# Block factors and split inputs brought by DMAs, GpSimd's order changed, and small constants held in PSUM, in a cross-attention and FFN kernel

## The diff under test

The TensorE transposes of the inputs are replaced: ScalarE and GpSimd split the block in SBUF (`split_h`, `split_l`, laid on `gy`), and two DMA transposes bring it to the tile's inputs. The matmul with `spread` and VectorE's copy of its result are replaced by four DMAs per block. In GpSimd's order, the split comes at the head of a quad, the second half of the FFN's rounding (over 1024 elements) goes one slot later, and `ln_power` two slots later. The mask `diag_of` and VectorE's group maxima, exponents and tops are kept in the bank `bank_t`, which is free in the turns. The first turn keeps some paths of its own.

```diff
         x_ring = sb("x_ring", [P, RING * DIM], F32)
-        c_in = sb("c_in", [P, 2, DIM], F32)
-        xn = sb("xn", [P, 2, DIM], F32)
+        inputs = sb("inputs", [P, 2, 2 * DIM], F32)
+        xn, c_in = inputs[:, :, 0:DIM], inputs[:, :, DIM:2 * DIM]
         y_out = sb("y_out", [P, 2, DIM], F32)
...
         gy = sb("gy", [P, 2 * DIM], F32)
+        split_h, split_l = (gy[:, i * DIM:(i + 1) * DIM].bitcast(F16) for i in range(2))
         ssq, ms, rms = sb("ssq", [P, 2], F32), sb("ms", [P, 2], F32), sb("rms", [P, 2], F32)
...
         h_in = sb("h_in", [P, DIM], BF16)
-        h_amax, h_expo, h_add, h_top = (sb(n, [P, DIM // GROUP], F32) for n in ("h_amax", "h_expo", "h_add", "h_top"))
+        h_add, g_add = sb("h_add", [P, DIM // GROUP], F32), sb("g_add", [P, FF // GROUP], F32)
+        diag_bank = bank_t[:, 0:SEQ]
+        h_amax, h_expo, h_top = (bank_t[:, SEQ + i * (DIM // GROUP):SEQ + (i + 1) * (DIM // GROUP)] for i in range(3))
+        g_amax, g_expo, g_top = (bank_t[:, 2 * SEQ + i * (FF // GROUP):2 * SEQ + (i + 1) * (FF // GROUP)] for i in range(3))
         h_tmp = ln_out
...
         up, act_out, g_q, g_T = (ff_area[:, i * FF:(i + 1) * FF] for i in range(4))
-        g_amax, g_expo, g_add, g_top = (sb(n, [P, FF // GROUP], F32) for n in ("g_amax", "g_expo", "g_add", "g_top"))
         down = sb("down", [P, DIM], BF16)
...
+        def spread_count(b):
+            return 64 * (b.value - BLOCKS + 1)
+        def turned_count(b):
+            return 16 * (b.value - BLOCKS + 1)
+        def gram_slot(turn, u):
+            return 2 if turn.first == 0 and u == 0 else QUAD * u + 1
         def norm(b, u):
...
             return norm_of(k, b.first, u)
+        def both_inputs(b, u):
+            return k["inputs"][:, u % 2, :]
...
+                def spread_factors(b, block_turn, u):
+                    if b.exists(n_blocks) and b.first >= BLOCKS:
+                        need(sp, fb_done, b, n_blocks)
+                        for i in range(2):
+                            at = (block_turn.value % 2) * TILE + u * P + i * SEQ
+                            for half in range(2):
+                                sp.dma_start(factors[half * SEQ:(half + 1) * SEQ, at:at + SEQ],
+                                             f_block[i * SEQ:(i + 1) * SEQ, :]).then_inc(f_spread, 16)
+                def turn_inputs(b, block_turn, u):
+                    if b.exists(n_blocks):
+                        if block_turn.first >= 2:
+                            sp.wait_ge(k_mm, HEADS * (block_turn.value - 1))
+                        for dst, src, ready, done in zip(inputs_of(block_turn.first), (split_h, split_l), (xc_hi, xc_lo), (xh_turned, xl_turned)):
+                            need(sp, ready, b, n_blocks)
+                            sp.dma_start_transpose(dst[:, u, :, :], src[:]).then_inc(done, 16)
                 def turn_mid(b):
...
                     for u in range(BLOCKS):
+                        spread_factors(*block_of(turn, u, 3))
+                        turn_inputs(*block_of(turn, u, 4))
                         turn_probs(at_tile(turn, 8, 2 * u - 1))
...
                         if j == 0:
-                            need(pe, xc_lo, at_tile(turn, BLOCKS, BLOCKS - 1), n_blocks)
+                            if turn.first == 0:
+                                pe.wait_ge(xc_lo, BLOCKS)
+                            else:
+                                pe.wait_ge(xh_turned, turned_count(at_tile(turn, BLOCKS, BLOCKS - 1)))
+                                pe.wait_ge(xl_turned, turned_count(at_tile(turn, BLOCKS, BLOCKS - 1)))
                         project(product_bank(j, "q"), wq_h, wq_l, j, 0, turn.first).then_inc(q_mm, 1)
...
-                def turn_inputs(b, u, bank_p=bank_prep):
+                def gram_block(b, u, bank_p=bank_prep):
...
                         return
-                    need(pe, xn_done, b, n_blocks)
-                    pe.wait_ge(c_loaded[u], quarter_count(b, u))
+                    if b.first < BLOCKS:
+                        need(pe, xc_lo, b, n_blocks)
+                        pe.wait_ge(gram_lo, 2 * len(GRAM_PARTS))
+                    else:
+                        pe.wait_ge(xh_turned, turned_count(b))
+                        pe.wait_ge(xl_turned, turned_count(b))
                     if b.first > BLOCKS:
-                        need(pe, fs_done, b + -1, n_blocks)
-                    for i in range(2 * KC):
-                        src = (norm, context)[i // KC](b, u)
-                        mm = pe.transpose(bank_p[:, i * P:(i + 1) * P], src[:, (i % KC) * P:(i % KC + 1) * P], ident[:])
-                    mm.then_inc(xc_mm, 1)
-                def gram_block(b, u, bank_p=bank_prep):
-                    if not b.exists(n_blocks):
-                        return
-                    need(pe, xc_lo, b, n_blocks)
-                    if b.first < BLOCKS:
-                        pe.wait_ge(gram_lo, 2 * len(GRAM_PARTS))
+                        need(pe, fb_done, b + -1, n_blocks)
                     if b.first == BLOCKS - 1:
...
-                def spread_factors(b, bank_p=bank_prep):
-                    if b.exists(n_blocks):
-                        need(pe, fb_done, b, n_blocks)
-                        for i in range(2):
-                            mm = pe.matmul(bank_p[:, i * SEQ:(i + 1) * SEQ], spread[:, i, :], f_block[:],
-                                           start=True, stop=True)
-                        mm.then_inc(fs_mm, 1)
                 def ff_turn_in(b):
...
                         q_project(turn, n, j)
-                        if late_slot(turn, j) == 1:
-                            turn_inputs(Item(BLOCKS), 0)
                         head_scores(n + -1, at_tile(turn, 8, (j - 1) // 2), (j - 1) % 2)
-                        if s == 0 and late_slot(turn, j) != 0:
-                            spread_factors(ahead + -1)
                         if late_slot(turn, j) == 2:
...
                         out_block(n + -8, at_tile(turn, HEADS, QUAD * u - 5), product_bank(j, "o"), (u - 2) % 4, s)
-                        if s == 0 and late_slot(turn, j) != 0:
-                            turn_inputs(ahead, u)
                         if s == 0:
                             ff_up(fresh + -1, 0)
+                        if j == gram_slot(turn, u):
+                            gram_block(ahead, u)
                         if s == 1:
-                            gram_block(ahead, u)
                             ff_up(fresh + -1, 1)
...
                                            ACT.Identity, bias=vecs[:, j:j + 1]).then_inc(q_hi, 1)
-                        if late_slot(turn, j) == 1:
-                            inputs_high(turn, Item(BLOCKS), 0)
+                        if s == 0 and late_slot(turn, j) != 0:
+                            inputs_high(block_of(turn, u, 4)[0], u)
                         b = fresh + -1
...
                             act.activation(v_h[:, u % 2, s, :], product_bank(j, "v")[:], ACT.Identity).then_inc(v_hi, 1)
+                            if late_slot(turn, j) == 1:
+                                inputs_high(Item(BLOCKS), 0)
                             need(act, k_mm, n, n_heads)
...
                             act.activation(dst, bank_ff[:].bitcast(BF16), ACT.Identity).then_inc(w_out, 1)
-                        if s == 0 and late_slot(turn, j) != 0:
-                            inputs_high(turn, block_of(turn, u, 4)[0], u)
                         if turn.first == n_tiles - 1 and j == 11:
...
-                def inputs_high(turn, b, u, bank_p=bank_prep):
+                def inputs_high(b, u):
                     if b.exists(n_blocks):
-                        need(act, xc_mm, b, n_blocks)
-                        act.activation(inputs_of(b.first // BLOCKS)[0][:, u, :, :].rearrange("p s t -> p (s t)"), bank_p[:],
-                                       ACT.Identity).then_inc(xc_hi, 1)
+                        need(act, xn_done, b, n_blocks)
+                        act.wait_ge(c_loaded[u], quarter_count(b, u))
+                        if b.first > BLOCKS:
+                            act.wait_ge(xh_turned, turned_count(b + -1))
+                            need(act, gy_step, b + -1, n_blocks, GY_STEPS, 3)
+                        else:
+                            act.wait_ge(gy_step, 3 * BLOCKS)
+                        act.activation(split_h[:], both_inputs(b, u), ACT.Identity).then_inc(xc_hi, 1)
...
+                def inputs_low(b, u):
+                    if b.exists(n_blocks):
+                        need(pool, xc_hi, b, n_blocks)
+                        if b.first > BLOCKS:
+                            pool.wait_ge(xl_turned, turned_count(b + -1))
+                        pool.tensor_tensor(split_l[:], both_inputs(b, u), split_h[:], ALU.subtract).then_inc(xc_lo, 1)
                 def inner_norm(b, u):
...
                         ahead, fresh = block_of(turn, u, 4)[0], block_of(turn, u, -5)[0]
```

(84 more changed lines are left out.)

## The computation

```python
q = rms_norm(layernorm(x) @ q_w + q_b, nq_s)          # rms over all 2048 features
k = rms_norm(ctx @ ki_w + ki_b, nki_s)                # the same
v = ctx @ vi_w + vi_b
x = x + softmax(q k^T / sqrt(128)) v @ o_w + o_b      # per sequence and head
# FFN on layernorm(x), in bf16
def mx_quant(x):                                      # groups of 32 features
    amax = jnp.max(jnp.abs(xb), axis=-1, keepdims=True)
    scale = jnp.exp2(jnp.floor(jnp.log2(amax)) - 6)
    return jnp.clip(jnp.round(xb / scale), -128, 127) * scale
x = bf16(layernorm(x)); h = bf16(layernorm(x) * ln_w + ln_b)
h = gelu(bf16(mx_quant(h) @ mx_quant(W1) + b1))
x = x_in + bf16(x + bf16(mx_quant(h) @ mx_quant(W2) + b2))
```

## Where the time went without the edit

| | |
|---|---|
| median of 3 runs | 1106.66 us |
| profiled execution, its own time | 1106.8 us |
| its span | 1105.0 us |
| TensorE (PE) busy | 1038.5 us (94%) |
| VectorE (DVE) busy | 945.6 us (86%) |
| GpSimd (POOL) busy | 645.1 us (58%) |
| ScalarE (ACT) busy | 555.6 us (50%) |
| granted TensorE clock, mean | 0.986 |
| chain that ended last | DVE 36%, POOL 24%, PE 16%, issue 12%, ACT 6% |
| DMA share of 16 engines, mean slice | between 20 and 40% in the middle |

### One profiled run, no edit

How to read it: one execution, slowest core, us unless ns; L and a number is a source line. 1 busy time by engine, 2 the same in 40 slices (tenths; PEclk the granted TensorE clock), 3 DMA queues, 4 the chain that set the end, 5 groups by cost and what they waited for, 6 DMA issues and landing times.

```text
span 1105.0 us, 25389 instructions
## 1 busy us (share of the span) xinstructions
PE 1038.5 (94%) x9903; PEld 698.4 (63%) x9903; DVE 945.6 (86%) x2121; ACT 555.6 (50%) x852; POOL 645.1 (58%) x758
## 2 busy tenths in 40 slices
PE   7877999999999999999999999999999999999575
PEld 6744656666666666666666666666666666656543
DVE  5988887888888988898888988898888988888695
ACT  3543445455555555554555555554555555555244
POOL 3235443456766666666766666666766666665546
PEclk9999999999999999999999999999999999999879
DMA  9324222222323322422323232323232222212200
GB/s 351 123 72 87 35 43 49 49 50 39 49 58 63 59 63 44 63 54 54 53 54 64 58 57 51 63 54 53 54 54 63 49 54 54 52 37 54 43 1 34
DMA packets 182519, 68.02 MB, mean 62 GB/s; under 512 B 163504, under 2 KB 179456, under 8 KB 181888
## 3 DMA queue, kind: packets, MB, share of 16 engines
q1 hardware_dynamic: 182240, 66.35, 28.7%
q10 hardware_dynamic: 160, 0.04, 0.0%
HBM read 22.06 MB, written 4.19 MB: 24 GB/s over the span
## 4 chain that ended last, share of the span: by engine, by line
DVE 36%; POOL 24%; PE 16%; issue 12%; ACT 6%; DMA 0%; POOLq 0%; SPq 0%; DVEq 0%
PE bank L923 6%; POOL scores L1559 5%; POOL g_tmp L742 4%; POOL g_tmp L740 4%; DVE a_l L1965 4%; DVE q_l L1920 3%; PE bank L970 3%; POOL scores L1570 3%; DVE ff_area L1834 3%; PE bank L1005 2%; DVE v_l L1725 2%; DVE h_expo L160 2%; POOL y_out L1521 2%; DVE row_max L1941 2%; DVE k_l L1947 2%
## 5 line engine op out<-in xcount | busy, mean ns | idle before, releaser
L1339 ACT ACTIVATE q_h<-bank,vecs 128x512 f16<-128x512 f32 x128 | 87.7, 685 | 177.8 <-PE bank L923 177.5
L1965 DVE SCALAR_TENSOR_TENSOR a_l<-bank,vecs,a_h 128x512 f16<-128x512 f32 x124 | 92.6, 747 | 64.8 <-ACT a_h L1371 64.8
L1005 PE MATMUL bank<-wo_h,a_h 128*128 128x256 f16 x480 | 130.7, 272 | 3.7 <-issue 1.0
L1005 PE MATMUL bank<-wo_h,a_l 128*128 128x256 f16 x480 | 130.8, 272 | 0.0
L1005 PE MATMUL bank<-wo_l,a_h 128*128 128x256 f16 x480 | 130.7, 272 | 0.0
L1559 POOL TENSOR_TENSOR scores<-scores,row_max 128x512 f32<-128x512 f32 x63 | 65.6, 1042 | 99.4 <-DVE row_max L1941 99.4
L1357 ACT ACTIVATE v_h<-bank 128x512 f16<-128x512 f32 x128 | 74.8, 584 | 74.4 <-PE bank L970 74.4
L988 PE MATMUL bank<-p_T,v_h 128*128 128x128 f16 x1024 | 100.4, 220 | 11.1 <-issue 11.1
L1725 DVE TENSOR_TENSOR v_l<-bank,v_h 128x512 f16<-128x512 f32 x128 | 87.7, 686 | 22.9 <-ACT v_h L1357 22.4
L988 PEld LDWEIGHTS bank<-p_T,v_h 128*128 128x128 f16 x1024 | 83.2, 99 | 34.0 <-issue 12.1
L956 PE MATMUL bank<-k_h,q_h 128*128 128x64 f16 x1024 | 103.0, 193 | 1.2 <-DVE k_l L1947 1.1
(11 more groups left out here) (394 smaller groups left out, 3296.5 us busy)
## 6 DMA issues: line engine op xcount, KB each, us to landing
x_ring<-in_x_dram SPq DMA_DIRECT2D x32, 128.0 KB, 2.5
c_in<-in_ctx_dram SPq DMA_DIRECT2D x30, 128.0 KB, 2.2
out_dram<-y_out SPq DMA_DIRECT2D x27, 128.0 KB, 1.7
raw_k<-in_L_xattn_ki_w_dram SPq DMA_DIRECT2D x4, 512.0 KB, 6.1
raw_q<-in_L_xattn_q_w_dram SPq DMA_DIRECT2D x4, 512.0 KB, 11.1
raw_v<-in_L_xattn_vi_w_dram SPq DMA_DIRECT2D x1, 2048.0 KB, 19.8
x_ring<-in_L_xattn_nq_s_dram SPq DMA_DIRECT2D x1, 1024.0 KB, 10.3
ff_area<-in_L_xattn_nki_s_dram SPq DMA_DIRECT2D x1, 1024.0 KB, 12.6
```

The costliest lines, as they stand in the source:

```text
L1005: mm = pe.matmul(bank_o[:, 0:DIM], a[:, quad % 2, h, s * P:(s + 1) * P], w[:, head * DIM:(head + 1) * DIM], start=h == 0 and i == 0, stop= ...
L1339: act.activation(q_h[:, j % 2, :, half], product_bank(j, "q")[:].rearrange("p (b t) -> p b t", t=SEQ), ACT.Identity, bias=vecs[:, j:j + 1] ...
L1965: dve.scalar_tensor_tensor(a_l[:, (u - 1) % 2, s, :], product_bank(j, "a")[:], value_bias(j), a_h[:, (u - 1) % 2, s, :], ALU.add, ALU.subt ...
```

## Measured

Faster: a run takes 4.0% less time than it did.

The changed kernel takes 1061.69 us (median of 4 runs, 1059.38 to 1063.15) against 1106.24 us before: a ratio of 0.9595, 95% interval 0.9572 to 0.9617, or 44.6 us less.

A forecast was written before the change was run, and what follows sets the result against it. The prediction took TensorE as the bound in the steady turns. 25 us of removed matmuls and at most 11 us of ended waits made 25 to 36 us; it took 31 us off, to 1076 us, range 1065 to 1091 us.

The forecast's parts named there:

- What TensorE loses.: Steady turns: spread matmuls (0.47 us) and input transposes (0.43 us) leave TensorE's stream, 0.90 us per block, 25 us for 28 blocks.
- That all of it lies on the path.: Seven turns: the 25 us of matmuls and transposes taken off TensorE shorten the kernel's time in full.
- TensorE is the bound: its queue is full: Steady turns: TensorE sets the pace, waiting only once, 0.4 us, per quad of about 31 us.
- The stall.: TensorE's 0.4 us wait per quad for v's low part should mostly go, at most 11 us over 28 quads.
- The prediction's two terms: 25 us for work leaving TensorE's stream, and at most 11 us for its wait for v's low part.
- The first turns.: First turn: the new split between v and k on ScalarE may give back 1 to 3 us.
- VectorE's small operations.: Mask (0.92 us) and exponents (0.85 us) wait for GpSimd's SBUF use; a PSUM operand saves 0.6 us each.
- GpSimd's order.: Second rounding moves to a slot where GpSimd waits up to 3.1 us for VectorE, so probabilities come earlier.
- The way to the slower side.: Late DMA transposes stall TensorE at the Gram product, 1.5 us in each of 28 quads: 1124 us; slower: chance 0.08.

## Afterwards

### Why the prediction was right in its direction and wrong in its size

The main cause of the 44.6 us: the kernel before did not run at TensorE's pace but at that of a loop over VectorE, GpSimd and ScalarE, 31.05 us per quad of four heads against the 30.18 us that TensorE's stream needs, and the change shortened both. The relief of the loop alone (GpSimd's order and the small constants in PSUM, TensorE's work untouched) brought 26.7 us. The DMA part alone, which takes the 0.90 us per block off TensorE, brought 6.8 us. On top of the relief it was worth 1079.6 - 1061.7 = 18.0 us, and putting only those matmuls back as idle work cost 23.0 us. The prediction had 25 us for the matmuls and took 6 us, at most 11, for the relief.

The chain of work that ended last in the kernel before goes once round in one quad, from a mask to the next, and no matmul is in it. Some of its pieces (start, duration, engine, tile and line), among them the mask, the 8 exponents and the second rounding (L742), which the relief shortens or moves:

```profile
595.17 0.93 DVE rk_diag L1769
...
597.12 0.86 DVE h_expo L160
...
600.97 0.73 POOL x_ring L1541
...
605.57 1.04 POOL scores L1559
606.61 1.88 POOL g_tmp L740
...
608.56 1.91 POOL g_tmp L742
610.47 1.01 POOL scores L1570
...
612.65 0.69 DVE v_l L1725
...
626.22 0.92 DVE rk_diag L1769
```

**What TensorE loses.** The prediction read 0.47 + 0.43 = 0.90 us per block from distances of starts. Right: with the work put back the quad grew from 29.27 to 30.18 us, 0.91 us. Its 25 us for 28 blocks were too much even beside the relief: of the 18.0 us, the 20 steady quads account for all (603.6 to 585.4 us), and the first eight quads gained nothing (234.5 to 234.7 us); as idle work it did cost 5.4 us there (240.1 us).

**That all of it lies on the path.** Wrong as a statement about the kernel before, though in the steady quads it came true beside the other two parts. The step that failed is "TensorE is the bound: its queue is full". It rested on a full queue (PE was busy 98% of the time from 400 to 900 us) and one short wait. The page's chain of work said otherwise: DVE 36%, POOL 24%, PE 16%. With the DMA part alone the quad was still 30.85 us: TensorE's standstill grew from 0.87 to 1.58 us and ate most of what had been freed. The 0.20 us that did come off are those of VectorE's copy of the factors, which stood in the loop (its way from the 8 exponents to `row_max` fell from 7.68 to 7.49 us); TensorE's 0.90 us did not.

**The stall.** The step that sets the miss in size. The prediction took it as 0.40 us per quad from the list of waits, at most 11 us over 28 quads. By starts it is 0.56 us at that place and 0.28 us more at a second place that the list of PE did not name, together 0.84 us; the relief took 0.87 us off each steady quad. The prediction's two terms give at most 28 x 1.30 = 36 us, of which it took 31; the 28 quads of the first seven turns became 9.0 + 35.2 = 44.2 us shorter, 1.78 us for each steady one.

**The first turns.** The prediction gave them 1 to 3 us back. The first two turns, eight quads, became 9.0 us shorter (243.8 to 234.7 us). Which part did it is not settled, and each figure here is from one execution. GpSimd's order alone took them to 241.8 us and the constants in PSUM on top of it to 234.5 us, 7.3 us for the constants; but with the DMA part there as well the constants were worth only 1.2 us (235.9 us without them). The weights' quantisation also uses them. Its clamp over 512 elements, in the kernel before and then after (minimum/median/maximum ns):

```profile
L1906 DVE TENSOR_TENSOR g_tmp<-x_ring,g_top x4: 682/1174/1345, 96.6 to 121.6; 128x512 bf16<-128x512 f32 x4
```

```profile
L1940 DVE TENSOR_TENSOR g_tmp<-x_ring,bank x4: 677/678/680, 103.2 to 124.2; 128x512 bf16<-128x512 f32 x4
```

These four make 1.7 us of VectorE's time; with the constants back in SBUF they took 681 to 1573 ns.

The new path has waits there: TensorE waited 3.9 us for the first DMA transpose and 3.9 us for the first mask, where the kernel before had waited 7.7 us in the same stretch (76 to 110 us) for other things. Its granted clock was 0.78 between 76 and 104 us, where it had been 1.00. Six projection matmuls took 2.56 us in that stretch against 1.29 us elsewhere, the 1.2 GHz level against 2.4. Before the change such stretches lay further on, with 0.89 between 104 and 120 us and 0.95 between 140 and 172 us; with the relief alone there was none up to 172 us. The DMA part does not bring them by itself: with the DMA part and the constants in PSUM, but GpSimd's order of before, the clock was 1.00 from 40 to 172 us, and the eight quads took 229.8 us. What these clock levels cost in all was not separated; the changed kernel itself took 1063.1 us in the two executions with a mean clock of 0.981 and 1059.4 us in the one with 0.987.

**VectorE's small operations.** Right in size: 0.92 to 0.28 us for the mask and 0.85 to 0.17 us for the exponents, forecast as 0.6 us each. The assumption, that they wait for GpSimd and that an operand in PSUM ends it, held; for the mask the size is luck all the same, as shown below. The waiting fits the timelines. Before the change, VectorE and then GpSimd:

```profile
626.22 0.92 DVE L1769 TENSOR_SCALAR rk_diag<-diag_of,rms 128x64 f32<-128x64 f32 x1
```

```profile
626.05 1.04 POOL L1570 TENSOR_TENSOR scores<-scores,row_inv 128x512 f32<-128x512 f32 x1
```

The mask ended at 627.14 us, 0.05 us behind the end of GpSimd's pass at 627.09. The 8 exponents did the same, 628.16 to 629.01 behind a pass that ended at 628.98. After the change the exponents began at 629.07, inside a pass of GpSimd that went from 628.64 to 629.79, and took 0.17 us. The Trainium skill, "SBUF — State Buffer", section "Who interferes with whom", says that a VectorE instruction in a 2-port mode and one of GpSimd take a shared port pair in turn, the whole instruction long, while one with at most one SBUF input outside those modes uses its own. The traces agree on both sides: held up to the end of the pass in SBUF, not held with the operand in PSUM.

The mask shows both sides at the same place of the schedule. With GpSimd's order of before it begins 0.87 us ahead of the end of GpSimd's pass; beside the DMA part it then took 924 ns from SBUF and 275 ns from PSUM (the first two lines, 400 to 900 us). But GpSimd's order alone, with the mask in SBUF, already brought it to 285 ns (the third line): behind VectorE's moved layer-norm statistics it begins 0.13 us ahead of that end. In the changed kernel the mask stands there too, and in SBUF it took 245 ns, so its 0.65 us did not come from PSUM in this schedule. What the constants in PSUM gave there were the exponents, of 8 groups (793 to 174 ns) and of 32 groups (528 to 200 ns).

```profile
L1802 DVE TENSOR_SCALAR rk_diag<-diag_of,rms 128x64 f32<-128x64 f32 x17 | 15.7, 924 | 0.0
```

```profile
L1802 DVE TENSOR_SCALAR rk_diag<-bank,rms 128x64 f32<-128x64 f32 x16 | 4.4, 275 | 0.0
```

```profile
L1774 DVE TENSOR_SCALAR rk_diag<-diag_of,rms 128x64 f32<-128x64 f32 x17 | 4.9, 285 | 0.0
```

**GpSimd's order.** Right in its direction: the second rounding of 1.91 us left the way of the probabilities, and the order alone, in the kernel before, took 0.64 of the 0.87 us off the quad and 13.9 of the 26.7 us off the time. The constants alone were not tried there. Within the order, the moves of the rounding, of `ln_power` and of VectorE's statistics were not told apart, so that the rounding did most of it is argued from the chain and not shown.

**The way to the slower side.** DMA transposes that come late for the Gram product: it did not happen in the steady turns, where TensorE has no wait at all in the changed kernel; the new transposes landed 2.5 us (one of four groups 3.3 us) after their issue, those of the probabilities still in 3.2 us. It did happen once, 3.9 us, in the first turn.

### What to carry to other kernels

A busy share of 98% does not make an engine the pace: measure its stream from start to start against the period, and look at the chain of work when it runs through others. When an engine's stream and a loop over other engines lie within 3% of each other, parts of a change do not add up: here 26.7 us and 6.8 us alone, 44.6 us together, so time them together. Read a stall of pipelined matmuls as the excess of the distance between starts, since the waits count from modelled ends and showed 0.40 of 0.84 us; the waits of the weight loads named the second place too.

### What was not expected of the hardware

How slow a small SBUF operation of VectorE is depends on when it comes. The same mask operation in SBUF took 924 ns in the kernel before and 245 ns in the changed kernel with the constants back in SBUF, where a pass of GpSimd ended (633.17 us) 0.13 us after it began (633.04 us), and not 0.87 us; the exponents of 32 groups took 182 ns in the one and 528 ns in the other, ending at 609.88 us behind a pass of GpSimd that ended at 609.85 us. A shift of the schedule moves this cost from one operation to another.
